# A Mamba layer and an expert layer on one core: head and tail written out on their own, masked scores in two buffers, half of a unit's scaled additions a slot later

## The chip, the cores and the metric

One core of a Trainium2 chip. The metric is device microseconds of one execution. The profile names TensorE PE (its weight loads PEld), VectorE DVE, ScalarE ACT, GpSimd POOL and SyncE SP; all DMAs of this kernel are issued from the SP queue.

## What is computed

Input is 4 sequences (batches) of 512 tokens with 512 features, float32. Per batch:

```python
proj = layernorm(x) @ in_proj_w.T          # gate 8192 | x 8192, B 1024, C 1024 | dt 128
xBC = silu(causal_conv4(proj_xBC) + conv_b)
dt = softplus(dt + dt_bias);  dA = -exp(A_log) * dt
cum = cumsum(dA within a chunk)            # the kernel's chunks are 128 tokens
y = within a chunk: (C @ B.T) * exp(cum_i - cum_j) * dt  applied to x,
    plus across chunks: (C * exp(cum)) @ carried state,  plus D * x
g = y * silu(gate); g = g * rsqrt(mean(g*g per group) + eps) * norm_w
x1 = x + layernorm(g @ out_w.T)
f = layernorm(x1) @ base_w.T + base_b + 2 * (two of 8 experts' low-rank products, softmax weights)
out = x1 + layernorm(f)
```

There are 8 groups of 16 heads of 64; B and C belong to a group.

## The kernel before

A unit is one group of one batch (32 units, batch by batch); a pair is two heads, 128 rows of x (8 pairs to a unit, 256 in all, numbered q). The program is one list of slots, from -20 to 270, written out by hand for each engine: in slot k an engine does its steps for the pairs k-1 to k+2 in a fixed order, and waits on semaphores for what it needs. Each engine works through its own list in order.

In the steady slot k PE does: `project("x", k+2)` (twelve products of 128x128 by 128x512), `within(k)` (the scores applied to x, into bank `pY`), `turn(k+1)` (transposes into `pW`; it waits for `state_ok` of `advance(k)`), then steps of other work, `output(k-1)` (twelve products with the split output weights, into the four banks `pO`), `across(k)`, `project("g", k+2)`, `carry(k+1)`. At pair 3 and 4 of a unit the next unit's B and C are projected; at pair 5 `score` makes C times B into `pY`, at pair 6 `turn_b` transposes B into it. Items of projections, transposes and small products take turns in two banks, `pA[n % 2]`; `bank_free(n)` waits for the reader of item n-2.

VectorE in slot k: `advance(k)` (the carried state), `scores(k+1)` (decays `S` times the masked scores `Gm`), at pair 6 `mask_score` for the next unit (it must wait until the last `scores` of the unit has read `Gm`), `skip(k)`, `scale_x(k+1)`, `convolve("x", k+2)` (three instructions), `inherit(k)` (writes `yi`), steps of other work, and at pair 0, last in the slot, the four `accumulate(u-1, c)`, which add a unit's output banks, scaled, to `acc`. ScalarE: `silu_gate`, `hi`, `decay_lag` and `decay` (the decays' subtraction and exponentials), `first_tap`, `silu`, and in the first pass `hi_o` and `hi_c`, which split raw weights into a high and a low part. GpSimd: `lo`, `lo_c`, `weigh_x`, `sum_y`, `gate`, `sum_squares` and the small roots.

In the first pass (slots up to 63) weights come raw from memory, are split, stored to scratch and loaded from there in later passes. The raw tiles go through eight places; SP loads in slot k those that are split in slot k+1.

A batch's dt goes through a softplus in three steps of VectorE: `soft_1`, `soft_2` (ScalarE's exponential ahead of it), `soft_3` (ScalarE's logarithm ahead of it); then `sum_decay` makes cumulative sums, which are stored to scratch (`store_cum`, `store_ec`) and read back, one row copied to all partitions, as `S` and `EC`. For batches 1 to 3 this lies in slots 48 to 56, 112 to 120 and 176 to 184, with `soft_3` in slots 50, 114 and 178; for batch 0 in slots -20 to -5, all ahead of the first pair. The closing layers of a batch (`stats_f`, `add_1`, `norm_f`, `turn_f`, `route`, `pick`, `weigh`, `turn_low`, `expert`, `add_base`, `scale_fo`, `add_x1`) are spread over slots of the next batch; those of the last batch lie in slots 258 to 270, four tiles one slot apart.

Of the kernel before, what the change touches and what calls it, by code (L numbers as in the profile page):

```python
# [8 lines left out]
ALU = mybir.AluOpType  # L9
# [29 lines left out]
SOFT = 11  # L39


def layer(nc, a, dr, out):

    with ExitStack() as ctx:
# [18 lines left out]
        Gm = sb("Gm", [P, CH, P])  # L63
# [34 lines left out]
        e = sb("e", [P, SEQ])  # L98
        va = sb("va", [P, SEQ])
        vb = sb("vb", [P, SEQ])  # L100
        vm = sb("vm", [P, SEQ])
# [24 lines left out]
        def sems(n, name):  # L126
# [7 lines left out]
        (par_in, ffn_in, ec_in, cum_out, ec_out, consts, item, tapped, tap, conved, silued, gated, turned, xdt_ok,  # L134
# [4 lines left out]
                "par_in ffn_in ec_in cum_out ec_out consts item tapped tap conved silued gated turned xdt_ok "  # L139
# [3 lines left out]
        (i_stat, i_var, i_step, i_rstd, x_norm, x_hi, x_copy, x_lo, z_ok, soft, soft_e, soft_ln, a_exp, dt_ok, dl_ok,  # L143
         cum_ok, neg_ok, cumT_ok, ecT_ok) = (
            sem(n) for n in (
                "i_stat i_var i_step i_rstd x_norm x_hi x_copy x_lo z_ok soft soft_e soft_ln a_exp dt_ok dl_ok "
                "cum_ok neg_ok cumT_ok ecT_ok").split())
        (f_stat, f_var, f_step, f_rstd, f_scaled, x1_ok, f_norm, f_xT, rout_ok, f_top, gap_ok, f_idx, idx_ok, ex_ok,
         f_w, low_ok, lowT_ok, fo_ok, fo_scaled, f_done) = (
            sem(n) for n in (  # L150
                "f_stat f_var f_step f_rstd f_scaled x1_ok f_norm f_xT rout_ok f_top gap_ok f_idx idx_ok ex_ok "
                "f_w low_ok lowT_ok fo_ok fo_scaled f_done").split())
# [4 lines left out]
        SLOTS = range(-20, NPAIR + 15)  # L157
# [4 lines left out]
        def b_slot(u):  # L162
            return XC * (u - 1) + 3 if u > 0 else -12

        def c_slot(u):
            return XC * (u - 1) + 4 if u > 0 else -11

        extra = {}
        for u in range(UNITS):
            extra[b_slot(u)] = ("b", u)  # L170
            extra[c_slot(u)] = ("c", u)
# [6 lines left out]
        BS = GROUPS * XC  # L178
        used = set(extra)

        def open_slot(k):
            while 0 <= k < NPAIR and k in used:
                k += 1
            used.add(k)
            return k
# [10 lines left out]
        for b in range(BATCH):  # L196
            last = b == BATCH - 1
            start = NPAIR + 2 if last else BS * (b + 1) + 3
            for t in range(CH):
                n = CH * b + t  # L200
                k = start + t if last else start + 5 * t
# [4 lines left out]
                k = k + 3 if last else open_slot(k + 3)  # L206
                place(k, n, "ft")
                k = k + 1 if last else open_slot(k + 1)
                place(k, n, "fr")
                place(k + 1, n, "weigh")  # L210
                k = k + 2 if last else open_slot(k + 2)
                place(k, n, "fl")
                k = k + 1 if last else open_slot(k + 1)
                place(k, n, "ff")
                place(k + 1, n, "f_out")
        for b in range(BATCH):
            for t in range(CH):
                n = CH * b + t
                k = -16 + t if b == 0 else open_slot(BS * (b - 1) + 34 + 4 * t)
# [4 lines left out]
                k = k + 1 if b == 0 else open_slot(k + 1)  # L224
# [4 lines left out]
            k = k + 4 if b == 0 else open_slot(k + 4)  # L229
            place(k, b, "pr")  # L230
            k = k + 1 if b == 0 else open_slot(k + 1)
            place(k, b, "pc")
            k = k + 1 if b == 0 else open_slot(k + 1)
            place(k, b, "pq")
            place(k + 1, b, "store_cum")
            assert k + 1 < (-2 if b == 0 else BS * b - 3), (k, b)


        item_at, conv_at, w_at = {}, {}, {}
        for k in SLOTS:  # L240
            if is_pair(k + 2):
                item_at["x", k + 2] = len(item_at)
                conv_at["x", k + 2] = len(conv_at)
                w_at["x", k + 2] = len(w_at)
            if extra_of(k):
                item_at[extra_of(k)] = len(item_at)
                conv_at[extra_of(k)] = len(conv_at)
                w_at[extra_of(k)] = len(w_at)
            for step in ("pd", "pt", "pr", "pc", "pq", "ff", "fl", "fr", "ft"):
                if k in at[step]:  # L250
                    item_at[step, at[step][k]] = len(item_at)
            if is_pair(k + 2):
                item_at["g", k + 2] = len(item_at)
                w_at["g", k + 2] = len(w_at)
# [13 lines left out]
        for k in SLOTS:  # L268
            for which, step in ((2, "ff"), (1, "add_1"), (0, "f_stats")):
                if k in at[step]:  # L270
                    f_at["stats", which, at[step][k]] = len(f_at) + 1

# [1157 lines left out]
```

## Time and profile before

| | |
|---|---|
| runs shown | 3425.79, 3435.41, 3434.5 us; median 3434.5 |
| the profiled execution | 3443.3 us; span of its instructions 3441.4 |
| PE | 3300.6 us busy, 96% of the span |
| VectorE, ScalarE, GpSimd | 2416.5, 2616.7, 1822.2 us busy |
| mean granted TensorE clock | 0.985 |
| DMA | 696.33 MB, mean 202 GB/s |

Busy time of PE is that of pipelined instructions. A line of an engine in the timeline gives start, duration, engine, line of the code, operation and operands, the number of instructions merged in it, and in brackets the idle time before it with what ended it.

### The profile page before, as it was taken

The page shows a single profiled execution, that of the slowest core. Times are in us where ns is not written, and L with a number is a line of the kernel's source. Part 1 is how long each engine was busy: PE and PEld are TensorE (multiplying, and loading weights), DVE is VectorE, ACT ScalarE, POOL GpSimd, SP SyncE. Part 2 cuts the span into 40 slices and gives each one's busy share as a digit, 9 for nine tenths or more (in the row PEclk, how much of TensorE's full clock was granted, in tenths as well). Part 3 has the DMA queues.
Part 4 walks back from the last instruction along what each step waited for, and adds up shares of the span by engine and source line. Part 5 has one row for each costly group of instructions (what it writes and reads, how often), then busy time and mean ns, then how long its engine had stood idle before and what let it go on. Part 6 is the DMA issues. An engine that isn't in the chain of part 4 may idle for free. (4 is left out here: it accounts for less than half of the span.)

```text
span 3441.4 us, 58494 instructions
## 1 busy us (share of the span) xinstructions
PE 3300.6 (96%) x19408; PEld 2696.3 (78%) x19408; DVE 2416.5 (70%) x4143; ACT 2616.7 (76%) x5071; POOL 1822.2 (53%) x1612
## 2 busy tenths in 40 slices
PE   5999999989999999999999999999999999999995
PEld 3787888877887787887888777887888878788883
DVE  4677677777677776767667777668667777666664
ACT  3999988879877777777877776777777777777781
POOL 1677777767555444544444444545444544444443
PEclk8999999999999999999999999999999999999997
DMA  3777777767655555555665555565556555565651
GB/s 148 261 270 265 244 262 260 266 228 256 239 196 183 181 193 202 188 192 177 202 203 199 180 189 184 203 205 190 188 192 203 188 189 184 178 199 197 200 175 36
DMA packets 240168, 696.33 MB, mean 202 GB/s; under 512 B 29952, under 2 KB 67072, under 8 KB 239744
## 3 DMA queue, kind: packets, MB, share of 16 engines
q1 hardware_dynamic: 239872, 692.60, 59.2%
q8 instruction: 160, 2.62, 0.3%
q14 instruction: 136, 1.11, 0.1%
HBM read 577.13 MB, written 115.34 MB: 201 GB/s over the span
## 5 line engine op out<-in xcount | busy, mean ns | idle before, releaser
L539 PE MATMUL pA<-xT,Wc 128*128 128x512 f32 x6912 | 1742.0, 401 | 14.3 <-DVE conv L951 10.2
L539 PEld LDWEIGHTS pA<-xT,Wc 128*128 128x128 f32 x6912 | 1262.1, 189 | 268.7 <-issue 13.0
L605 PE MATMUL pO<-Wo,gT 128*128 128x512 f32 x3072 | 784.8, 404 | 12.8 <-issue 12.5
L951 DVE SCALAR_TENSOR_TENSOR conv<-pA,par,conv 128x511 f32<-128x511 f32 (+2 forms) x960 | 716.2, 746 | 59.8 <-ACT conv L754 37.0
L605 PEld LDWEIGHTS pO<-Wo,gT 128*128 128x128 f32 x3072 | 571.5, 191 | 144.6 <-issue 24.7
L1295 POOL TENSOR_TENSOR y<-y,yi 128x384 f32<-128x384 f32 x256 | 266.8, 1042 | 716.2 <-DVE yi L1017 716.1
L795 ACT ACTIVATE S<-S,tok 128x128 f32<-128x128 f32 x2048 | 627.8, 389 | 8.3
L1280 POOL TENSOR_TENSOR xw<-xdt,tok 128x384 f32<-128x384 f32 x256 | 215.5, 842 | 523.1 <-DVE xdt L999 523.1
L986 DVE TENSOR_TENSOR S<-S,Gm 128x1024 f32<-128x1024 f32 x256 | 473.1, 1848 | 0.0
L779 ACT ACTIVATE sgate<-pA 128x512 f32<-128x512 f32 x256 | 151.5, 592 | 416.8 <-POOL y L1300 409.5
L1304 POOL TENSOR_TENSOR gT<-y,gT 128x512 fp32r<-128x512 f32 x256 | 382.6, 1495 | 107.6 <-ACT gT L834 100.9
L1017 DVE TENSOR_TENSOR yi<-pW,EC 128x384 f32<-128x384 f32 x256 | 142.4, 556 | 368.0 <-PE pW L575 318.5
L1300 POOL TENSOR_TENSOR y<-y,sgate 128x512 f32<-128x512 f32 x256 | 334.3, 1306 | 37.3 <-POOL y L1295 0.9
L772 ACT ACT_TABLE_LOAD x257 | 329.7, 1283 | 4.7
L801 ACT ACT_TABLE_LOAD x255 | 327.2, 1283 | 4.6
L1313 POOL TENSOR_TENSOR ssq<-ssq,sq 128x512 f32<-128x512 f32 x224 | 320.6, 1431 | 0.1
L564 PEld LDWEIGHTS pY<-S,xdt 128*64 128x64 f32 x4096 | 219.1, 136 | 112.3 <-issue 69.1
L1007 DVE SCALAR_TENSOR_TENSOR y<-hsT,par,pY 128x512 f32<-128x512 f32 x256 | 190.7, 745 | 161.0 <-PE pY L564 161.0
L564 PE MATMUL pY<-S,xdt 128*64 128x128 f32 x4096 | 280.1, 279 | 21.4 <-DVE Gm L960 21.4
L802 ACT ACTIVATE S<-S 128x1024 f32<-128x1024 f32 x256 | 267.3, 1044 | 0.0
L974 DVE SCALAR_TENSOR_TENSOR prev<-prev,cdec,pW 128x64 f32<-128x64 f32 x1024 | 242.1, 278 | 18.1
L754 ACT ACTIVATE conv<-pA,par 128x512 f32<-128x512 f32 x320 | 243.8, 762 | 13.2 <-PE pA L539 11.1
(141 smaller groups left out, 3446.1 us busy)
## 6 DMA issues: line engine op xcount, KB each, us to landing
Wc<-scratch_wc SPq DMA_DIRECT2D x432, 512.0 KB, 5.8
S<-scratch_cum SPq DMA_DIRECT2D x256, 512.0 KB, 4.3
Wo<-scratch_wo SPq DMA_DIRECT2D x192, 512.0 KB, 4.1
scratch_wc<-Wc SPq DMA_DIRECT2D x144, 512.0 KB, 6.3
EC<-scratch_ec SPq DMA_DIRECT2D x512, 96.0 KB, 2.9
scratch_wo<-Wo SPq DMA_DIRECT2D x64, 512.0 KB, 4.5
raw<-in_wc SPq DMA_DIRECT2D x73, 256.0 KB, 3.7
base<-in_wc SPq DMA_DIRECT2D x71, 256.0 KB, 3.8
```

Of the source, the lines that this page charges most:

```text
L539: mm = pe.matmul(pA[n % 2][:, :], Wc[:, w % NW, wl, k, :], xT[:, (u // GROUPS) % 2, xl, k, :], start=(m == 0), stop=(m == 3 * KT - 1))
L564: mm = pe.matmul(pY[h * HD:(h + 1) * HD, c * P:(c + 1) * P], xdt[:, q % 2, c * P + h * HD:c * P + (h + 1) * HD], S[:, q % 3, h, c, :], sta ...
L605: mm = pe.matmul(pO[c][:, :], gT[:, gl, c * P:(c + 1) * P], Wo[:, q % NO, wl, :], start=(p == 0 and m == 0), stop=(p == XC - 1 and m == 2))
L772: act.activation(dst, conv[:, t % 2, :], ACT.Silu).then_inc(silued, 1)
L795: last = act.activation(S[:, q % 3, h, c, :], S[:, q % 3, h, c, :], ACT.Relu, bias=tok[:, b % 2, g, NEG, j:j + 1])
L801: act.activation(cdec[:, q % 4, :, :], cdec[:, q % 4, :, :], ACT.Exp, scale=-1.0).then_inc(cdec_ok, 1)
L802: act.activation(S[:, q % 3, :, :, :].rearrange("p h c i -> p (h c i)"), S[:, q % 3, :, :, :].rearrange("p h c i -> p (h c i)"), ACT.Exp, ...
L951: ins = dve.scalar_tensor_tensor(out=conv[:, t % 2, s:], in0=pA[n % 2][:, 0:SEQ - s], scalar=tap_of(kind, q, TAPS - 1 - s), in1=conv[:, t ...
L986: dve.tensor_tensor(S[:, q % 3, :, :, :].rearrange("p h c i -> p h (c i)"), S[:, q % 3, :, :, :].rearrange("p h c i -> p h (c i)"), Gm[:, ...
L1300: pool.tensor_tensor(y[:, q % 2, :], y[:, q % 2, :], sgate[:, q % 2, :], ALU.mult).then_inc(g_ok, 1)
L1304: pool.tensor_tensor(gT[:, 1, :], y[:, q % 2, :], gT[:, 0, :].bitcast(F32), ALU.subtract).then_inc(g_lo, 1)
L1313: pool.tensor_tensor(ssq[:, :], ssq[:, :], sq[:, :], ALU.add).then_inc(ss_sum, 1)
```

## The change

Eight things change.

1. *Head.* The slots below 0 are gone; each engine gets a written-out list for batch 0. The four tiles' steps are interleaved, their transposes and dt products go to the banks `pO`, `pW` and `pY` as well (`bank_of`, `behind`), ScalarE makes the copies `xnT` for batch 0, each load of parameters has its own semaphore, and the softplus's VectorE steps stand ahead of the convolutions, beside the projections of B, C and the first x.
2. *Masked scores.* `Gm` has two buffers, and `mask_score` goes ahead of `scores` in its slot.
3. *Scaled additions.* `accumulate(u-1, 2)` and `(u-1, 3)` move to the next slot, behind `scores`.
4. *Softplus.* Ten VectorE steps instead of twelve; the addition of `vm` to the logarithm goes to GpSimd (`add_ln`), last of its work on that slot's pair. The four scratch tiles are gone: it works in the input tiles of the same batch, in `acc`.
5. *Raw loads* are issued in the slot whose weights they carry, not one earlier.
6. *Last pairs.* In the last two slots `across` goes ahead of `output`; VectorE takes the last two sums of squares; the ones product goes ahead of the last `output`, which tells of each bank on its own (`o_last`).
7. *Tail.* The last batch's four tiles are written out interleaved; `expert` is cut into `expert_base` and `expert_low`; the last tile's residual addition is done by VectorE; its input loads come in slots 248 to 251.
8. In `soft_3`, `vm` is made from `vb` ahead of `tok`, not from `tok`.

```diff
-        Gm = sb("Gm", [P, CH, P])
+        Gm = sb("Gm", [P, 2, CH, P])
...
-        SLOTS = range(-20, NPAIR + 15)
+        SLOTS = range(NPAIR + 1)
...
+        for key, bank in (
+                (("pt", 0), pO[0]), (("pt", 1), pO[1]), (("pd", 0), pW), (("pt", 2), pO[2]), (("pd", 1), pY),
+                (("pt", 3), pO[3]), (("pd", 2), pW), (("pd", 3), pY), (("b", 0), None), (("c", 0), None),
+                (("x", 0), pO[1]), (("pc", 0), pY), (("pr", 0), pO[0]), (("pq", 0), pW), (("g", 0), pO[2]),
+                (("x", 1), pO[3]), (("g", 1), None)):
+            add_item(key, bank)
...
                     for n in range(NRAW, len(raw_at)):
-                        if raw_slot[n] == k + 1:
+                        if raw_slot[n] == k:
                             load_raw(n)
...
# PE, head
+                turn_x(0)
+                turn_x(1)
+                pe.wait_ge(wdt_in, 16)
+                dt_product(0)
+                turn_x(2)
+                dt_product(1)
+                turn_x(3)
+                dt_product(2)
+                dt_product(3)
+                project("b", 0)
+                project("c", 0)
+                project("x", 0)
+                sum_decay("pc", 0)
+                sum_decay("pr", 0)
+                turn_cum(0)
+                project("g", 0)
+                project("x", 1)
+                pe.wait_ge(neg_ok, 1)
+                score(0)
+                project("g", 1)
+                pe.wait_ge(cumT_ok, 1)
+                turn(0)
+                turn_b(0)
+                project("x", 2)
+                carry(0)
...
# PE, slots
+                    if k >= NPAIR - 2 and is_pair(k):
+                        across(k)
+                    if k == NPAIR:
+                        sum_squares(u - 1)
                     if is_pair(k - 1):
                         output(k - 1)
-                    if is_pair(k):
+                    if k < NPAIR - 2:
                         across(k)
...
# PE, tail
+                expert_base(LAST)
+                turn_f(LAST + 2)
+                route(LAST + 2)
+                turn_low(LAST)
+                expert_low(LAST)
+                turn_f(LAST + 3)
+                route(LAST + 3)
+                expert_base(LAST + 1)
...
# ScalarE, end of the head
+                silu("x", 1)
+                copy_bt(0)
+                decay_lag(0)
+                decay(0)
+                decay_lag(1)
+                decay(1)
+                hi_o(0)
...
# VectorE, slots
                     if is_pair(k):
                         advance(k)
+                    if p == SCORE + 1 and u + 1 < UNITS:
+                        mask_score(u + 1)
                     if is_pair(k + 1):
                         scores(k + 1)
-                    if p == SCORE + 1 and u + 1 < UNITS and k >= -2:
-                        mask_score(u + 1)
+                    if k > XC and p == 1:
+                        accumulate(u - 1, 2)
+                        accumulate(u - 1, 3)
                     if is_pair(k):
                         skip(k)
...
+                    if k > NPAIR - 2:
+                        sum_squares(k - 1)
...
-                    if 0 < k <= NPAIR and p == 0:
-                        for c in range(CH):
-                            accumulate(u - 1, c)
+                    if k > 0 and p == 0:
+                        accumulate(u - 1, 0)
+                        accumulate(u - 1, 1)
...
# VectorE, softplus
                 def soft_3(b):
-                    dve.wait_ge(soft_ln, b + 1)
-                    dve.tensor_add(va[:, :], va[:, :], vm[:, :]).then_inc(soft, 1)
+                    dve.wait_ge(soft_m, b + 1)
+                    dve.wait_ge(soft, at + 6)
+                    dve.tensor_mul(va, va, vb).then_inc(soft, 1)
...
# GpSimd
+                def add_ln(b):
+                    _, va, _, vm = soft_tiles(b)
+                    pool.wait_ge(soft_ln, b + 1)
+                    pool.tensor_tensor(va, va, vm, ALU.add).then_inc(soft_m, 1)
...
-                    if is_pair(k - 1) and p != 0:
+                    if is_pair(k - 1) and p != 0 and k < NPAIR - 1:
                         sum_squares(k - 1)
+                    if k in at["soft_3"]:
+                        add_ln(at["soft_3"][k])
```

## Rows read from the trace of the kernel before

**Rows 1.** The page: busy time, granted clock in 40 slices, costliest group

```profile
PE 3300.6 (96%) x19408; PEld 2696.3 (78%) x19408; DVE 2416.5 (70%) x4143; ACT 2616.7 (76%) x5071; POOL 1822.2 (53%) x1612
...
PEclk8999999999999999999999999999999999999997
...
L539 PE MATMUL pA<-xT,Wc 128*128 128x512 f32 x6912 | 1742.0, 401 | 14.3 <-DVE conv L951 10.2
```

**Rows 2.** Windows: length, busy time of PE, PEld, DVE, ACT, POOL, clock, DMA

```profile
100.00:120.00 20.00, 20.00 (x123) 16.39 (x123) 13.72 (x24) 19.30 (x39) 15.66 (x12) 1.00 0.61 195
...
896.00:3300.00 2404.00, 2367.34 (x14062) 1937.64 (x14061) 1719.99 (x2932) 1808.47 (x3522) 1160.41 (x1056) 1.00 0.57 193
...
3390.00:3442.00 52.00, 30.04 (x92) 17.50 (x92) 30.77 (x113) 5.47 (x13) 14.17 (x28) 0.73 0.05 21
```

**Rows 3.** Waits of PE, 100 to 3350 us: total, times, longest

```profile
PE pW L550 <- DVE prev L974: 30.0, 24, 4.9
PE pY L564 <- DVE Gm L960: 21.4, 27, 1.4
```

**Rows 4.** Timeline of the head, all engines

```profile
10.18 0.69 DVE L1040 BATCH_NORM_STATS2 i_stats<-acc 128x6 f32<-128x512 f32 x1 [9.18 <-DMA par<-in_params]
...
28.84 4.36 PE L539 MATMUL pA<-xT,Wc 128*128 128x512 f32 x12 [2.01 <-DVE xT L1058]
...
55.58 0.69 DVE L1109 TENSOR_TENSOR vm<-tok,a_b 128x512 f32<-128x512 f32 x1
...
56.32 2.08 PE L659 MATMUL pA<-vm,rest 128*128 128x512 f32 x2 [15.24 <-DVE vm L1109]
...
62.76 0.37 SPq L425 DMA_DIRECT2D scratch_cum<-vb  x1
...
69.79 2.45 ACT L795 ACTIVATE S<-S,tok 128x128 f32<-128x128 f32 x8
...
75.40 5.46 PE L539 MATMUL pA<-xT,Wc 128*128 128x512 f32 x12 [3.90 <-DVE conv L951]
...
87.75 1.09 PE L564 MATMUL pY<-S,xdt 128*64 128x128 f32 x16
```

**Rows 5.** DMA issues, 0 to 90 us: times, KB each, us to landing

```profile
acc<-in_x SPq DMA_DIRECT2D x4, 256.0 KB, 3.4
```

**Rows 6.** Timeline of VectorE, slot 70: the masking behind the scores

```profile
986.30 0.69 DVE L960 TENSOR_TENSOR Gm<-pY,mask 128x512 f32<-128x512 f32 x1
```

**Rows 7.** Timeline of VectorE, slot 64: a unit's four scaled additions

```profile
919.33 2.73 DVE L1034 SCALAR_TENSOR_TENSOR acc<-pO,rv,acc 128x512 f32<-128x512 f32 x4 [1.47 <-issue]
```

**Rows 8.** Timelines of VectorE, GpSimd and PE in slots 50, 51 and 114

```profile
732.26 1.39 DVE L1096 TENSOR_TENSOR va<-va,vb 128x512 f32<-128x512 f32 x1
...
738.50 1.64 DVE L1109 TENSOR_TENSOR vm<-tok,a_b 128x512 f32<-128x512 f32 x1
...
731.77 1.33 POOL L1295 TENSOR_TENSOR y<-y,yi 128x384 f32<-128x384 f32 x1 [3.12 <-DVE yi L1017]
...
743.17 1.08 PE L550 MATMUL pW<-ident,hsT 128*128 128x128 f32 x4 [4.91 <-DVE prev L974]
...
1576.03 0.69 DVE L1109 TENSOR_TENSOR vm<-tok,a_b 128x512 f32<-128x512 f32 x1
```

**Rows 9.** Timelines of SP and ScalarE: raw loads, and a split

```profile
705.78 0.61 SPq L366 DMA_DIRECT2D base<-in_wo  x1
...
716.64 0.71 ACT L821 ACTIVATE Wo<-raw,par 128x512 fp32r<-128x512 f32 x1
```

**Rows 10.** Timeline of the tail, all engines

```profile
3373.93 0.56 DVE L1017 TENSOR_TENSOR yi<-pW,EC 128x384 f32<-128x384 f32 x1 [7.14 <-PE pW L575]
...
3379.57 5.46 PE L605 MATMUL pO<-Wo,gT 128*128 128x512 f32 x12 [5.68 <-issue]
...
3387.77 2.73 DVE L1034 SCALAR_TENSOR_TENSOR acc<-pO,rv,acc 128x512 f32<-128x512 f32 x4 [1.46 <-POOL rv L1290]
...
3412.08 4.03 PE L699 MATMUL pA<-base,xnT 128*128 128x512 f32 x8
```

More of the change, by code:

```diff
@@ L38 @@
 SCORE = 5
-SOFT = 11
+SOFT = 9
 def layer(nc, a, dr, out):
@@ L194, in place @@
                 at[step][k] = n
-        for b in range(BATCH):
-            last = b == BATCH - 1
-            start = NPAIR + 2 if last else BS * (b + 1) + 3
+        for b in range(BATCH - 1):
             for t in range(CH):
                 n = CH * b + t
-                k = start + t if last else start + 5 * t
+                k = BS * (b + 1) + 3 + 5 * t
                 place(k - 3, n, "f_load")
@@ L239, in layer, with add_item @@
-        item_at, conv_at, w_at = {}, {}, {}
+            assert k + 1 < BS * b - 3, (k, b)
+        item_at, bank_of, behind, conv_at, w_at = {}, {}, {}, {}, {}
+        ring, latest = [pA[0], pA[1]], []
+        def add_item(key, bank=None):
+            if bank is None:
+                bank = ring[0]
+                ring.reverse()
+            n = len(item_at)
+            item_at[key] = n
+            bank_of[n] = bank
+            behind[n] = next((m for m, other in reversed(latest) if other is bank), None)
+            latest.append((n, bank))
+            if key[0] in ("x", "b", "c"):
+                conv_at[key] = len(conv_at)
+            if key[0] in ("x", "b", "c", "g"):
+                w_at[key] = len(w_at)
@@ L1205, in _ @@
                 dve.wait_ge(consts, 6)
-                dve.wait_ge(par_in, 64)
+                stats_x(0)
+                stats_x(1)
+                norm_x(0)
+                stats_x(2)
+                norm_x(1)
+                stats_x(3)
+                norm_x(2)
+                dve.wait_ge(bias_in, 16)
+                bias_dt(0)
+                norm_x(3)
+                lo_x(0)
+                bias_dt(1)
+                lo_x(1)
+                bias_dt(2)
+                bias_dt(3)
+                soft_1(0)
+                lo_x(2)
+                lo_x(3)
+                soft_2(0)
+                soft_3(0)
+                copy_cum(0)
+                copy_cumT(0)
+                dve.wait_ge(par_in, 16)
+                convolve("b", 0)
+                convolve("c", 0)
+                convolve("x", 0)
+                mask_score(0)
+                convolve("x", 1)
+                scale_x(0)
+                scores(0)
+                lo_o(0)
                 for k in SLOTS:
@@ L1347, in _ @@
                                    base=0, pattern=[[1, P]], channel_multiplier=-1).then_inc(consts, 1)
+                for n in range(CH):
+                    root_x(n)
+                for n in FIRST[0:3]:
+                    lo_c(n)
+                add_ln(0)
+                for n in FIRST[3:] + brought[-2]:
+                    lo_c(n)
+                weigh_x(0)
                 for k in SLOTS:
```

437 lines of the change are left out of this document (296 added, 141 removed).

## The prediction

> **What bounds the kernel now.** I read the page's header first [rows 1]: TensorE (PE) is busy in 96% of the span, but its granted clock is 8 or 7 tenths in the first and last slice and full in between. So the middle is bound by PE and only a wait that PE itself feels is worth anything there, while head and tail are chains. The windows say the same stage by stage [rows 2]: from 896 to 3300 us PE is busy 2367.34 of 2404.00 us; from 3390 on 30.04 of 52.00, at a granted 0.73. In the head it sits idle for 15.2 us at one stretch [rows 4]. Then the waits that end PE's idle time between 100 and 3350 us [rows 3]: 30.0 us for `prev` (`turn` waits for `advance`) and 21.4 us, 27 times, for `Gm` (`within` waits for `mask_score`). These two are nearly all of it. A steady slot of the pair loop is 11.25 us, read from the spacing of the first `within` products.
>
> **The change, part by part.**
>
> *Head* [rows 4, 5]. Before: statistics at 10.18, held by the wait for all four parameter loads; first projection at 28.84; last softplus step at 55.58; sums stored at 62.76; decays read at 69.79; first `within` product at 87.75. After: a tile's statistics wait for its own load only, which was issued at 0.80 and lands 3.4 later, so at 4.2. Between first statistics and first projection lay 18.7 us, in which each tile's transposes and dt products took turns in two banks; with seven banks and all four tiles interleaved I keep 17, so the first projection starts at 21. The dt products are done by 19 and the softplus then needs its 12.1 us (44.17, its first step just ahead of the rows shown, to 56.3), until 31: it is covered by three projections (B, C, x0) at 4.36 each, until 34. Before, PE idled 15.2 us for it. Were that cover gone, those 12 us would come back. Two decay sums (2.1), the transposes (1.1) and one copy (0.7) make the store 38 instead of 62.76. Store to read took 7.0, so the decays are there at 45. Meanwhile PE has g0, x1, the scores, g1, two sets of transposes, x2 and the first `carry`: 4 x 3.2 + 1 + 1.2 + 0.8, until 53. ScalarE works in the order written: it copies `Bt` after the transposes, near 49.5, then subtracts (2.45 + 0.2), loads the table and takes the exponentials (2.5), and VectorE multiplies (1.2): 56.4. That is 31.3 us less than 87.75. Bounds: if store to first product stays 25.0 us as it was, 63, a gain of 25; if the projections run at the 3.02 us that one takes on average (1742.0 us for 6912 products, twelve to a projection [rows 1]), about 52.5, a gain of 35; if they run at the 5.46 seen at 75.40, near 64. Against this stands a debt: ScalarE still owes the second pair's decays (3.9) when the first `within` starts, which before were already done, and in the first slots it is busy 19.30 of 20 us [rows 2], so the debt is repaid slowly. I take 3 of it. **Head: -28, from -20 to -34.**
>
> *Masked scores* [rows 3, 6]. `mask_score` (0.69) stood behind `scores`, as `Gm` had one buffer. It now comes first. `score` ends 0.9 us after `carry`; `advance` (1.3) starts at the end of `carry`, so `mask_score` ends 2.1 us after it, while PE still has a projection of 2.9 behind `score`: 3.8. The 21.4 us go. The scores that are pushed back 0.7 us are for the next slot's `within`, 11 us away, and what follows on VectorE starts when it did. Bounds: 0 (VectorE arrives late anyway) and 21.4. **-20, from -15 to -21.4.**
>
> *Scaled additions* [rows 7]. The four cost 2.73 us at the end of every eighth slot, and `advance` follows at once. But `turn` did not wait there: its waits lie in other slots, and from 919.33 on VectorE works without a gap until the end of the next slot's `inherit`, so moving 1.37 us past `advance` and `scores` leaves `skip` and all behind it where they were. `output` reads the banks in order, c=2 and c=3 some 1.4 us later, when they are free. **0, from -3 to +3.**
>
> *Softplus of batches 1 to 3* [rows 8]. `soft_2` keeps five steps. `soft_3` falls from six to four, but the addition to the logarithm goes to GpSimd (POOL), behind that slot's `sum_y`, `gate` and `sum_squares`, and VectorE waits for it with `lo_o` and the next slot's `advance` behind it; for that `advance` PE already waited 4.91 us at 743.17. Batch 1: POOL starts `sum_y` at 731.77; four operations at 1.0 to 1.3 and their gaps make 5.1, so VectorE resumes at 736.9. Its four steps run beside POOL's `lo` and three `lo_c`, so I price them as the rows in company with POOL (1.39 and 1.64, mean 1.52): 736.9 + 4 x 1.52 = 743.0 against 740.1 before, +2.9. Batches 2 and 3 have only `lo` left on POOL: by the same reckoning VectorE resumes at 1574.4, and 1.39 + 3 x 0.69 bring it to 1577.9 against 1576.7, +1.2 each. **+5, from +1 (half of it absorbed) to +10 (PE's clock falls in the longer gap).**
>
> On such pairs the Trainium skill (SBUF — State Buffer, Who interferes with whom) says that a VectorE instruction with two SBUF inputs and a GpSimd one that reads SBUF exclude each other, and that the later waits for the whole of the other. By that rule batch 1's four steps would take 4 x (0.69 + 1.27) = 7.8 instead of 6.1 us, an estimate, and the sum below would be -54. The trace agrees that they slow each other, 0.69 alone against 1.39 to 1.64, but on no row by the whole of a POOL operation.
>
> *Raw weights on the SP queue* [rows 9]. In the first 61 slots the raw tiles are loaded in the slot that splits them, not in the one before. The load used at 716.64 was issued at 691.66, just ahead of the rows shown; a slot later is 705.78. With 4 to 7 us to landing it is there 4 to 7 us before its use. The later splits of a slot have more room. **0.**
>
> *Tail* [rows 10]. `across` now goes ahead of `output` in the last two slots. `within` of the last pair slips 1.6 us (`output` moves ahead of `carry`), but `yi` comes at 3368.7 instead of 3373.93. The last two sums of squares leave POOL for VectorE, so `lo` follows `gate` at once, and the ones product goes ahead of the last `output`, which starts at 3375.2 instead of 3379.57. At 5.46 us it ends at 3380.7; the additions follow bank by bank, the last at 3381.5 instead of 3390.5: -9 (-6 if `lo` is late, -10 at 4.39 us). From the first statistics the four tiles took 51.0 us to the end, the first base products at 3412.08, 21.7 in. In the new order they start 16 in, ahead of their low-rank half: 16 + 4 x 3.7 + two tiles' transposes, copy and routing (3.5 each) + 4 x 1.3 = 43, less 2 for overlap, and 5.9 for the last tile's addition, moments, scaling, sum and store: 47. **-4; tail -13, from -8 to -17.**
>
> **Sum.** -28 - 20 + 0 + 5 + 0 - 13 = -56. The profiled execution took 3443.3 us (span 3441.4), so 3387; the three runs shown have a median of 3434.5, 8.8 less, so **3378.5**. Its own range, with not all terms at one end, is 3364 to 3393.
>
> **Rivals.**
> 1. *ScalarE and the DMA engines give back the head.* In the first slots ScalarE is 96% busy [rows 2]; if the head only moves ScalarE's splitting of weights out of the old head into the first pass, PE waits for it there. Half of the head's gain lost: 3378.5 + 15 = 3393, with a spread of 8. For it: 19.30 of 20. Against: PE was 100% busy in the same window.
> 2. *The chains run better than priced*: head -34, tail -17, masked scores -21, softplus +2: -70, so 3364. For it: projections that follow each other closely run at 3.0.
> 3. *The second buffer doesn't do what it says*: VectorE arrives late at `mask_score`, and 20 us stay: 3399. Against it: `advance` starts at the end of `carry` in most slots.
> 4. *Slower: the raw loads arrive too late.* Place: ScalarE's splits in the first 61 slots. Above (56 + 10) / 61 = 1.1 us of PE waiting per slot it decides; loads that land 2 us after their use would cost 122 and give 3500. For it: SP issues in order and its loads stand behind waits for PE and VectorE. Against: the 4 to 7 us of room.
>
> **Chances.** Forecast 0.62; rival 1 0.17; rival 2 0.13; rival 3 0.04; rival 4 0.04 (a quarter of it within the bound). The range takes in rivals 1 and 2 and leaves out rival 4 and the ends of 1 and 3: 3358 to 3401. About 0.3%, 10 us, is what a measurement of this kernel can tell from no change. Rivals 1 to 3 are all faster by more; so faster 0.94, same 0.03, slower 0.03.
>
> **What would show it.** First `within` product near 56 us (52 to 64) and a first slot longer than the old 14.5; no PE wait for `Gm`, against 21.4; PE's three waits in the slots after `soft_3` longer by 1 to 3 us, with VectorE idle about 5 us before it, released by POOL; the same eighth slots (12.15 us); the last scaled addition some 15 us after the last `within`, and about 47 us from the first closing statistics to the end. The prediction is wrong if ScalarE waits for raw loads in the first pass, if PE's slots there are longer than 11.25 us without extra work, or if the span from first to last `within` doesn't shrink by about 10 to 15 us.

## The result, and the profile after

| | before | after |
|---|---|---|
| median of the runs, us | 3434.95 (3425.79 to 3435.56) | 3379.91 (3379.13 to 3383.83) |
| the profiled execution, its span, us | 3443.3, 3441.4 | 3383.83, 3380.9 |
| mean granted TensorE clock | 0.985 | 0.989 |

The ratio is 0.9848, with a 95% interval of 0.983 to 0.9866: 55 us less by the medians, 60.5 by the two profiled spans. The profiled executions took 8.4 and 3.9 us more than their kernels' medians, so a row below can hold what only that execution did.

From the page of the changed kernel, busy times and the granted clock in 40 slices; they answer to [rows 1]:

```profile
PE 3290.5 (97%) x19408; PEld 2690.6 (80%) x19408; DVE 2391.2 (71%) x4134; ACT 2615.3 (77%) x5073; POOL 1815.4 (54%) x1613
...
PEclk8999999999999999999999999999999999999998
```

Waits of PE from 60 to 3300 us (total, times, longest); beside [rows 3], the one for `Gm` is gone, and that for `prev` grew:

```profile
PE pW L596 <- DVE prev L1148: 34.0, 21, 7.0
PE pO L655 <- issue: 4.2, 11, 1.0
PE pA L585 <- DVE conv L1125: 2.2, 4, 1.3
```

Timeline of the head (start, duration, engine, line, operation; in brackets the idle time before it), beside [rows 4]: first statistics at 3.66, first projection at 17.93, decay sums at 29.29 behind 1.32 us of idle PE, store at 32.61, decays read at 43.82, first `within` at 50.05:

```profile
3.66 0.69 DVE L1217 BATCH_NORM_STATS2 i_stats<-acc 128x6 f32<-128x512 f32 x1 [2.67 <-DMA acc<-in_x]
...
17.93 7.32 PE L585 MATMUL pA<-xT,Wc 128*128 128x512 f32 x24 [3.42 <-DVE xT L1238]
...
29.29 1.12 PE L713 MATMUL pY<-acc,mask 128*128 128x512 f32 x2 [1.32 <-DVE acc L1282]
...
32.61 0.37 SPq L451 DMA_DIRECT2D scratch_cum<-acc  x1
...
43.82 2.45 ACT L908 ACTIVATE S<-S,tok 128x128 f32<-128x128 f32 x8
...
50.05 1.97 PE L610 MATMUL pY<-S,xdt 128*64 128x128 f32 x16 [3.59 <-DVE S L1160]
```

Timeline of the softplus of batch 1 in slots 50 and 51, beside [rows 8]. VectorE stands 5.14 us behind POOL's addition (L1579), its first step takes 1.75 us, PE waits 7.04 us for `prev`, and the projection behind that wait takes 4.82 us:

```profile
689.67 1.30 POOL L1579 TENSOR_TENSOR acc<-acc 128x512 f32<-128x512 f32 x1
690.92 1.29 POOL L1558 TENSOR_TENSOR gT<-y,gT 128x512 fp32r<-128x512 f32 x1
691.01 1.75 DVE L1275 TENSOR_TENSOR acc<-acc 128x512 f32<-128x512 f32 x1 [5.14 <-POOL acc L1579]
...
699.53 1.09 PE L596 MATMUL pW<-ident,hsT 128*128 128x128 f32 x4 [7.04 <-DVE prev L1148]
700.27 4.82 PE L585 MATMUL pA<-xT,Wc 128*128 128x512 f32 x12
```

Timeline of the tail, beside [rows 10]. `across` of pair 254 waits 2.68 us for `xdt`; the last `within` is at 3317.45, the ones product at 3325.94, the last `output` at 3327.67 (5.22 us), the last scaled addition at 3332.93:

```profile
3311.59 1.27 PE L621 MATMUL pW<-CT,prev 128*128 128x128 f32 x6 [2.68 <-DVE xdt L1173]
...
3317.45 1.09 PE L610 MATMUL pY<-S,xdt 128*64 128x128 f32 x16
...
3325.94 1.87 PE L669 MATMUL pW<-ones,ssq 128*128 128x1 f32 x8 [3.30 <-DVE ssq L1386]
3327.67 5.22 PE L655 MATMUL pO<-Wo,gT 128*128 128x512 f32 x12
...
3332.93 0.75 DVE L1211 SCALAR_TENSOR_TENSOR acc<-pO,rv,acc 128x512 f32<-128x512 f32 x1 [0.28 <-PE pO L655]
```

Where the 60.5 us of the two spans lie, read from the start of each slot's first `within` product in both traces:

| stretch | predicted | measured |
|---|---|---|
| to the first `within` | -31.3 | -37.7 |
| slot 0 (14.47, now 17.45 us) | +3 | +3.0 |
| slots of pair 5 (423.28, now 399.93 in sum) | -20 | -23.4 |
| slots of pair 1 (378.50, now 380.26 in sum) | 0 | +1.8 |
| slots 50, 51, 114, 115, 178 and 179 | +5 | +11.1 |
| slots 19, 27, 34 and 42 | 0 | -4.8 |
| slot 254 (7.74, now 10.72) and from the last `within` to the end (76.68, now 63.47) | -13 | -10.2 |

The rows add up to -60.2.

### The profile page after: what moved, and what is told of

It reads as the page before. It is cut to its first block, busy times and chain, and to the rows that moved or that the text cites. A ratio compares the mean times of both kernels' runs of the same rounds, so it can differ in the third digit from the quotient of the medians.

```text
span 3380.9 us, 58506 instructions
## 1 busy us (share of the span) xinstructions
PE 3290.5 (97%) x19408; PEld 2690.6 (80%) x19408; DVE 2391.2 (71%) x4134; ACT 2615.3 (77%) x5073; POOL 1815.4 (54%) x1613
## 3 DMA queue, kind: packets, MB, share of 16 engines
q14 instruction: 136, 1.11, 0.1%
## 4 chain that ended last, share of the span: by engine, by line
PE 89%; DVE 7%; issue 2%; ACT 1%; POOL 1%; DMA 0%; DVEq 0%; POOLq 0%; SPq 0%; ACTq 0%
PE pA L585 42%; PE pO L655 20%; PE pY L610 7%; PE pW L621 5%; PE pW L634 4%; PE pW L596 4%; PE pA L756 1%; PE pY L679 1%; DVE conv L1125 1%; PE pW L669 1%; DVE wf L1362 1%; DVE prev L1148 1%; PE pO L756 0%; ACT S L908 0%; DVE acc L1266 0%
## 5 line engine op out<-in xcount | busy, mean ns | idle before, releaser
L1125 DVE SCALAR_TENSOR_TENSOR conv<-pA,par,conv 128x511 f32<-128x511 f32 x954 | 711.4, 746 | 43.8 <-ACT conv L867 21.2
L1160 DVE TENSOR_TENSOR S<-S,Gm 128x1024 f32<-128x1024 f32 x256 | 449.4, 1756 | 5.4 <-ACT S L915 5.4
L1558 POOL TENSOR_TENSOR gT<-y,gT 128x512 fp32r<-128x512 f32 x256 | 374.0, 1461 | 106.2 <-ACT gT L947 99.3
L1143 DVE COPY prev<-pW 128x128 f32<-128x128 f32 x256 | 73.7, 288 | 248.9 <-PE pW L634 248.6
```

Source lines behind the costliest of these rows:

```text
L1125: ins = dve.scalar_tensor_tensor(out=conv[:, t % 2, s:], in0=bank_of[n][:, 0:SEQ - s], scalar=tap_of(kind, q, TAPS - 1 - s), in1=conv[:, t ...
L1160: dve.tensor_tensor(S[:, q % 3, :, :, :].rearrange("p h c i -> p h (c i)"), S[:, q % 3, :, :, :].rearrange("p h c i -> p h (c i)"), Gm[:, ...
L1558: pool.tensor_tensor(gT[:, 1, :], y[:, q % 2, :], gT[:, 0, :].bitcast(F32), ALU.subtract).then_inc(g_lo, 1)
```

## Experiments

Times are medians of a version's runs; the changed kernel has 3379.91, and the kernel before had 3434.2 to 3438.5 beside the runs below. Differences of a slot are against the trace of the changed kernel, except for e2, which stands against that of the kernel before.

**The head: wait for all parameters** (e8_wait_params)

```diff
+                dve.wait_ge(wdt_in, 16)    # and bias_in, a_in, par_in
                 stats_x(0)
```

> The changed kernel, with the first statistics waiting for all four parameter loads, as in the kernel before. There they were at 10.18 us, in the changed kernel at 3.66. Theory: the head is one chain from the first statistics to the first within product, so this one moves from 50.05 to about 56.5 and the time is 6 to 8 us longer (the parameters are now loaded behind two raw tiles, so they may land later than 10.2): 3386 to 3388. Rival: ScalarE's debt (its decays and splits, which set the first slots) is worked off meanwhile, and the first slots give half of it back: 3383.

3390.78 us (3390.16 to 3391.65). First statistics at 11.70 instead of 3.66 (the parameters now land behind two raw tiles), first `within` at 57.96: 8.04 us in, 7.91 out. Slot 0 is 17.51 us beside 17.45. So the head is one chain from the first statistics, the later start is paid in full, and the first slots give nothing back. By the medians the time is 10.9 us longer, more than expected. The first `within` behind the changed kernel's own head comes at 48.85 to 50.37 us in other traces (e3, e4, e6, e9, e11), which covers about 1 us of the other 3; the rest is not placed.

**The head: no cover for the softplus** (e7_no_cover)

```diff
+                sum_decay("pc", 0)
+                sum_decay("pr", 0)
+                turn_cum(0)
                 project("b", 0)
                 project("c", 0)
                 project("x", 0)
-                sum_decay("pc", 0)
-                sum_decay("pr", 0)
-                turn_cum(0)
```

> The changed kernel, with PE's decay sums and their transposes of batch 0 ahead of the first three projections instead of behind them, so that nothing covers the softplus in the head. Theory of the prediction: 12 us of softplus come back, less what the store of the sums gains by no longer standing behind x0: the first within product at 58 to 62 us instead of 50.05, and the time 8 to 12 us longer, 3388 to 3392. Rival: the head is set by ScalarE and the DMA engines (splitting of weights, store and read back of the sums), not by PE: first within product within 3 us of 50.05, and no change of the time.

3392.55 us (3390.03 to 3393.34), and the first `within` at 57.94. Timeline of its head:

```profile
27.47 2.08 PE L713 MATMUL pY<-acc,mask 128*128 128x512 f32 x2 [13.19 <-DVE acc L1282]
...
32.64 0.37 SPq L451 DMA_DIRECT2D scratch_cum<-acc  x1
```

PE idles 13.19 us ahead of the sums, which then take 2.08 and 1.92 us instead of 1.12 and 1.02, so the store is where it was (32.64 beside 32.61). What comes later is the work of PE that the idle time should have held. The theory holds, though both numbers lie just past its ranges: 57.94 is under 58, and 3392.55 is over 3392.

**Masked scores alone, on the kernel before** (e2_before_two_gm)

```diff
+                    if p == SCORE + 1 and u + 1 < UNITS and k >= -2:
+                        mask_score(u + 1)          # Gm[:, u % 2], waits for scores of unit u - 2
                     if is_pair(k + 1):
                         scores(k + 1)
-                    if p == SCORE + 1 and u + 1 < UNITS and k >= -2:
-                        mask_score(u + 1)
```

> The kernel before, with only the masked scores in two buffers and made ahead of the decays' masking. Theory of the prediction, as the trace after has it: PE's 27 waits for Gm (21.4 us) go, the slots of pair 5 shrink by 23 us in sum, so about 3412 us beside the 3434.9 of the kernel before; if slots 19, 27, 34 and 42 shrink here too (4.8 us together), they belong to this part, otherwise to another. Rival: the gain came from elsewhere in the change (VectorE earlier for another reason), and the edit alone gives under 8 us: over 3427.

3417.93 us (3413.99 to 3418.73), ratio 0.9948 (0.9934 to 0.9962): 17 us less, by the interval 13 to 23. By the trace the slots of pair 5 shrink by 23.4 us in sum (1.48 each at first, 1.14 in the rest of the first pass, 0.78 later), just as in the changed kernel. Slots 27 and 34 shrink too (0.89, 1.11), 19 hardly (0.26), and 42 grows by 0.63.

**Two buffers, old order** (e3_old_order)

```diff
                     if is_pair(k + 1):
                         scores(k + 1)
+                    if p == SCORE + 1 and u + 1 < UNITS:
+                        mask_score(u + 1)          # two buffers stay
```

> The changed kernel, with two buffers of masked scores, but made behind the decays' masking as in the kernel before. Theory: the second buffer only permits the order; what PE gains is the 1.2 us of scores that mask_score no longer stands behind. So PE's waits for Gm are back, near 21 us, and the time is 3400 to 3404 us. Rival: it is the wait for the buffer to be free that held mask_score, and the buffer alone keeps the gain: within 3 us of 3379.9.

3401.77 us (3400.53 to 3404.23). The waits of PE in its trace:

```profile
PE pY L610 <- DVE Gm L1134: 11.7, 20, 0.9
```

The time meets the theory, the trace only in part: the slots of pair 5 grow by 13.2 us, not 23. The buffer by itself keeps a little, since `mask_score` no longer waits for the `scores` ahead of it on its own engine: it started 0.10 us after their end before, and 0.08 us ahead of their end here, some 0.2 us per unit. And slots 13, 21 and 29, 1.48 us longer before, stay short here. The other larger differences between these two traces (1.4 and 1.5 us in slots 80 and 144, -1.1 in slot 137, 2.6 behind the last `within`) come and go between executions, as told at the end. So 13 of the 21.9 us between the medians are placed in the slots of pair 5; the rest is not.

**Scaled additions together again** (e4_additions_back)

```diff
-                    if k > XC and p == 1:
-                        accumulate(u - 1, 2)
-                        accumulate(u - 1, 3)
@@
-                        accumulate(u - 1, 0)
-                        accumulate(u - 1, 1)
+                        for c in range(CH if k < NPAIR else 2):
+                            accumulate(u - 1, c)
```

> The changed kernel, with all four scaled additions at the end of the first slot of a unit again. Theory of the prediction: moving two of them is worth nothing, 0 within 3 us; the second slots of the units together were 1.75 us longer than in the kernel before, so undoing the move should give 0 to 2 us back: 3378 to 3380 us. Rival: the move hides 1.37 us in each of 31 units, and undoing it costs up to 42 us (the first slots, or those after them, grow by over 0.5 us each).

3379.88 us (3378.29 to 3380.80). The slots of pair 1 give back 1.5 us in sum; 1.07 of it lies in slot 137, which is as short in e7, e9 and e11, where the move stays. The move is worth nothing.

**Raw weights a slot earlier** (e5_raw_earlier)

```diff
                     for n in range(NRAW, len(raw_at)):
-                        if raw_slot[n] == k:
+                        if raw_slot[n] == k + 1:
                             load_raw(n)
```

> The changed kernel, with the raw weights of the first 64 pairs loaded one slot earlier, as in the kernel before. Theory of the prediction: their loads have room either way, so no change: within 1 us of 3379.9, and no wait of ScalarE on a raw load in either. Rival: slots 19, 27, 34 and 42, which were 0.9 to 1.5 us shorter each than in the kernel before (4.8 together), owe this to the later loads (SP's queue is then free for the loads that stand behind them): they grow again, and the time is 4 to 5 us longer.

3382.55 us (3381.57 to 3385.35). Slots 27 and 42 grow by 0.31 and 0.83 us, 19 and 34 by 0.00 and 0.12: 1.3 of the 4.8, so neither holds whole.

**The softplus's addition on VectorE** (e1_add_ln_on_vector)

```diff
-                    dve.wait_ge(soft_m, b + 1)     # POOL's add_ln, which goes
+                    dve.wait_ge(soft_ln, b + 1)
+                    dve.tensor_add(va, va, vm).then_inc(soft_m, 1)
+                    dve.wait_ge(soft_m, b + 1)
```

> The changed kernel, with the addition to the softplus's logarithm on VectorE instead of POOL (batches 0 to 3). Theory: in the changed kernel VectorE stands 5.14, 5.12 and 5.13 us behind POOL in the slots of soft_3 (50, 114 and 178), PE then waits 7.04, 3.63 and 3.42 us for prev one slot later, and its next projection runs at a lower granted clock (4.6 to 4.8 us instead of 3.0). Without POOL these waits fall to at most the 4.91, 2.29 and 2.53 us that they were in the kernel before, and the projection behind them recovers in part: 7 to 13 us less than the changed kernel, about 3370 us. Rival: the loss lies in soft_2 and in the other early steps, or VectorE's fifth operation eats the gain: within 2 us of the changed kernel's 3379.9.

3371.49 us (3368.88 to 3373.43), 8.4 less. Timelines of VectorE and PE in the same slots as above:

```profile
685.63 0.68 DVE L1274 TENSOR_TENSOR acc<-acc 128x512 f32<-128x512 f32 x1
686.34 1.39 DVE L1277 TENSOR_TENSOR acc<-acc 128x512 f32<-128x512 f32 x1
...
691.05 1.50 DVE L1290 TENSOR_SCALAR tok<-acc 128x512 f32<-128x512 f32 x1
...
695.58 0.63 PE L596 MATMUL pW<-ident,hsT 128*128 128x128 f32 x4 [3.24 <-DVE prev L1148]
695.96 3.02 PE L585 MATMUL pA<-xT,Wc 128*128 128x512 f32 x12
```

VectorE goes on without a gap and ends one operation more 5.0 us sooner (692.55 beside 697.51); PE waits 3.24 instead of 7.04 us, and its next projection takes 3.02 instead of 4.82. Slots 51, 115 and 179 shrink by 5.93, 3.36 and 4.44: the theory.

**The softplus spread over slots** (e10_softplus_spread, e12_softplus_beside; both with the edit of e1)

```diff
-            place(k + 2, b, "soft_2")              # five steps
-            place(k + 3, b, "soft_3")              # five steps
-            k = open_slot(k + 4)
+            for i in range(5):                     # e10: 2, 1, 1, 3, 3 steps
+                place(k + 2 + i, b, "soft_%d" % (i + 2))
+            k = open_slot(k + 7)
```

In e12 the steps go to `k + 2`, `k + 5`, `k + 6` and `k + 7` (2, 2, 3, 3), and `open_slot(k + 8)` follows.

> The changed kernel, with the addition to the softplus's logarithm on VectorE and the ten VectorE steps of batches 1 to 3 that stood in two slots spread over five (2, 1, 1, 3 and 3 steps); everything behind them starts three slots later. Theory: with the addition on VectorE PE still waits 16.3 us for prev in the six slots of soft_2 and soft_3 (4.32, 3.24, 2.74, 1.82, 2.64 and 1.57), since VectorE has more work in these two slots than fits beside PE's; in the other slots it idles 3 to 5 us of 11 to 14. Spread out, under 5 us of these waits remain and the granted clock does not fall behind them: 10 to 16 us less than the 3371.5 of that version, about 3358. Rival: any step at a slot's end delays advance, whatever idle time the slot has elsewhere; then 15 slots pay 0.7 to 1.5 us each and the time is 3365 to 3375.

3362.54 us (3361.47 to 3364.56), ratio to before 0.9789 (0.9776 to 0.9802): 9 us less than e1. Its waits of PE from 60 to 3280 us:

```profile
PE pW L596 <- DVE prev L1148: 17.4, 21, 2.4
```

Slots 50, 114 and 178 fall to 12.11, 11.25 and 11.25 us (17.69, 14.07 and 15.35 in e1). Slots 52 and 53 take back 1.90 and 3.40, their fellows in the other two batches 0.4 to 0.5 each. Between theory and rival: spread steps are cheaper, not free.

> The version with the softplus on VectorE spread over slots, with none of its steps in the two slots in which VectorE also convolves the next unit's B and C (2 steps one slot after soft_1, then 2, 3 and 3 steps in the fourth to sixth slot). Theory: in the version before, PE waits 1.84 and 1.99 us for prev in slots 52 and 53 (0.4 and 1.3 in the other two batches), behind the steps that stood in slots 51 and 52, and runs its next job at a lower clock once; slots 53 to 55 have 4 us of idle VectorE time each. So these waits go: 4 to 8 us less than 3362.5, 3355 to 3358. Rival: the slots that take the steps over pay for them (the wait is made by what stands at a slot's end, whichever slot it is): within 2 us of 3362.5.

3362.45 us (3360.95 to 3363.75). The wait of 1.84 us in slot 52 goes, but the one in slot 53 is 2.80 us instead of 1.99, and in slot 58 `output` starts behind 1.88 us of idle PE that no releaser explains: the time is the rival's. Both versions beat the changed kernel by 17 us.

**The tail: early `across` in the last slot alone** (e6_across_last_only)

```diff
-                    if k >= NPAIR - 2 and is_pair(k):
+                    if k >= NPAIR - 1 and is_pair(k):
                         across(k)
```

> The changed kernel, with across ahead of output in the last slot alone, not in the last two. Theory: in slot 254 across waits 2.68 us for xdt of the last pair ahead of the output that could have run (the slot was 2.98 us longer than in the kernel before); with the old order there, slot 254 is 2 to 3 us shorter and the rest of the tail as it was: about 3377.5 us. Rival: the early across of pair 254 pays for itself, as the last pair's chain waits for its result; then the slot gets shorter, and the way from the last within product to the end (63.45 us) longer by as much: 3379.9.

3380.61 us (3379.82 to 3383.95): the rival. Slot 254 is 7.75 us again, but from the start of slot 254 to the ones product it takes 19.14 us, beside 19.21.

**The tail: last sums of squares as before** (e11_last_squares_back)

```diff
                     if is_pair(k - 1):
                         output(k - 1)
@@
-                    if 0 < k < NPAIR and p == 0:
+                    if k > 0 and p == 0:           # ones product behind the last output
                         sum_squares(u - 1)
```

The last two additions to `ssq` are on POOL again, too.

> The changed kernel, with the last two sums of squares on POOL again and the ones product behind the last output instead of ahead of it (across stays ahead of output in the last two slots). Theory of the prediction, from the trace after: the last output could start at 3325.4 instead of 3327.7 us, ends 2 us earlier, but the ones product (1.87), the mean and the root (1.6) and four additions of 0.75 then come behind it: the last scaled addition ends about 20 us after the last within product instead of 16.2, and the time is 3 to 5 us longer, 3383 to 3385. Rival: POOL's sum of squares fits in while PE runs the output, and the output that starts earlier pays for the ones product behind it: within 1.5 us of 3379.9.

3381.61 us (3378.55 to 3388.54). Timeline of its tail; the last `within` is at 3312.98:

```profile
3321.12 4.36 PE L655 MATMUL pO<-Wo,gT 128*128 128x512 f32 x12 [2.96 <-issue]
3325.32 0.95 PE L669 MATMUL pW<-ones,ssq 128*128 128x1 f32 x8
...
3327.94 2.73 DVE L1209 SCALAR_TENSOR_TENSOR acc<-pO,rv,acc 128x512 f32<-128x512 f32 x4 [1.47 <-POOL rv L1540]
```

The last addition ends 17.7 us after the last `within`, beside 16.2: by the trace this part of the rewrite is worth 1.5 us, not 4. The `output` that starts sooner here is also quicker (4.36 beside 5.22), and so is the ones product behind it (0.95 beside 1.87).

**The tail: base products late again** (e9_base_late)

```diff
-                expert_base(LAST)
                 turn_f(LAST + 2)
                 route(LAST + 2)
                 turn_low(LAST)
+                expert_base(LAST)
                 expert_low(LAST)                   # tiles 1 to 3 alike
```

> The changed kernel, with each closing tile's base products right before its low-rank product again, behind the transposes of the routing, instead of ahead of them. Theory of the prediction: of the 51.0 us that the four closing tiles took before, the order of the products saved about 4 (47.3 after); undone, the four tiles take 49 to 52 us and the time is 2 to 4 us longer: 3382 to 3384. Rival: the closing is bound by VectorE's chain of sums, moments and scalings, not by PE's order: within 1 us of 3379.9, and the gain came from the base products of the first tile alone or from the additions of the last unit being earlier.

3381.81 us (3381.15 to 3382.97). From the first closing statistics to the end: 49.3 us, beside 47.3 in the changed kernel and 50.1 in e1, whose closing has the changed kernel's order. The difference is no larger than that of one order with itself. What parts the traces is the clock of the first base products, here of the changed kernel, of e1 and of e9:

```profile
3348.12 3.60 PE L756 MATMUL pO<-base,xnT 128*128 128x512 f32 x8
```

```profile
3335.47 5.36 PE L756 MATMUL pO<-base,xnT 128*128 128x512 f32 x8
```

```profile
3348.90 5.08 PE L756 MATMUL pO<-base,xnT 128*128 128x512 f32 x8
```

The granted clock over them is 1.00, 0.67 and 0.71. The changed order has five traces with 3.60 (changed kernel, e4, e6, e7, e8), whose closing takes 47.2 to 47.4 us, and five with 5.3 to 5.5 (e1, e3, e5, e10, e12), which take 50.0 to 50.1. Beside the latter e9 is 0.8 us shorter. So no saving by the order of the products shows, as the rival has it, with one trace of e9 to go by; the medians' 1.9 us is not placed.

## Why the prediction was right, and where its terms were off

The forecast was 3378.5 and the median is 3379.91; the total is closer than its terms, whose errors partly cancel.

*Head: -28 predicted, -34.7 measured; the mechanism right, the size too small.* Two steps were priced too dear: 17 us kept between first statistics and first projection (14.3 measured), and 4.36 us for each covering projection (24 products in 7.32 us, so 3.66, and 2.88 for x0); with them the store was put at 38 (32.61). Taking the durations of the old head for the new one was the cause: there PE worked between long pauses. One step was priced too cheap: the softplus took 14.3 us on VectorE (14.97 to 29.23), not 12.1, so that it ends behind the third projection (27.97), not ahead of it; hence PE's 1.32 us of idle time. That the chain starts with the statistics, and that the projections cover the softplus, e8 and e7 show: 7.9 us each at the first product when undone. The 3 us on slot 0 came as predicted, but from the order of the list more than from a debt that is paid off slowly. ScalarE's split of the output weights stands behind the second pair's decays, VectorE waits for it, and `advance` and so PE (3.23 and 2.39 us) stand behind VectorE, as its timeline in the changed kernel shows:

```profile
53.14 0.75 DVE L1115 SCALAR_TENSOR_TENSOR Wo<-raw,par,Wo 128x512 fp32r<-128x512 f32 x1 [3.15 <-ACT Wo L934]
53.81 0.28 DVE L1143 COPY prev<-pW 128x128 f32<-128x128 f32 x1
```

It is not a backlog, since 8 us more of time in e8 don't shorten it; that moving the split would remove it was not tried. Rival 1 falls: the first slots give back 3 us, not half of the head's gain.

*Masked scores: -20 predicted, -23.4 measured.* Right, and e2 has the same 23.4 in the slots of pair 5 by itself. The wait rows of 21.4 left out little; rival 3 falls. e3 adds that the order, not the buffer, brings most of it in those slots; the buffer is what permits the order.

*Scaled additions: 0 predicted, +1.8 measured, and 0.0 by e4's median.* Right.

*Softplus: +5 predicted, +11.1 measured; this term was too small.* The delay itself was priced well. VectorE's wait for POOL was predicted at 5.1 us and is 5.14, 5.12 and 5.13; the four steps of batch 1 at 6.1 us and they take 6.5 (1.75, 1.64, 1.65 and 1.48). The Trainium skill's rule on shared SBUF access (SBUF — State Buffer, Who interferes with whom) gave 7.8 in the prediction's estimate; no step took 0.69 + 1.27 = 1.96, so the sum by the rows is the nearer. VectorE's delay reaches PE as 7.04, 3.63 and 3.42 us of waiting instead of 4.91, 2.29 and 2.53: 4.4 more, about the +5 forecast.

What the sum left out comes behind that wait. In batches 2 and 3 PE's next projection now runs at a lower clock (4.59 and 5.27 us), where it did not before (3.02 and 3.01); in batch 1 it ran low before already (4.45, now 4.82). Batches 1 and 2 in the kernel before (timeline of PE, beside [rows 8]):

```profile
743.91 4.45 PE L539 MATMUL pA<-xT,Wc 128*128 128x512 f32 x12
...
1578.08 0.63 PE L550 MATMUL pW<-ident,hsT 128*128 128x128 f32 x4 [2.29 <-DVE prev L974]
1578.47 3.02 PE L539 MATMUL pA<-xT,Wc 128*128 128x512 f32 x12
```

Batch 2 in the changed kernel, where the granted clock over the projection is 0.63:

```profile
1529.56 0.63 PE L596 MATMUL pW<-ident,hsT 128*128 128x128 f32 x4 [3.63 <-DVE prev L1148]
1529.95 4.59 PE L585 MATMUL pA<-xT,Wc 128*128 128x512 f32 x12
```

That was put at the far end of the range (+10) and belonged in the sum. Slots 50, 114 and 178 also wait 0.4 to 0.6 us longer for `prev` each, which no run explains. And a part of the 11.1 is luck: 3.7 of it, in slots 178 and 179, are steps of the clock that the trace of e4 does not have (below), while slot 114 was 1.5 us longer in the trace before than in that of e2, which has the same softplus. Six other traces with the changed softplus (e4, e5, e7, e8, e9, e11) spend 106.8 to 108.5 us in the six slots, the two with the old one 100.1 and 98.9, so 7 to 10 us is the fairer figure. e1 closes the case from the other side: without the wait for POOL 8.4 us come back, and the six slots take 96.0, less than before the change.

*Raw loads: 0 predicted.* Rival 4 falls: in the changed kernel ScalarE waits for no raw load. Slots 19, 27, 34 and 42 were 4.8 us shorter, which no term foresaw. What the prediction left out is another load on the same queue, that of `S`. ScalarE's waits for it in the whole trace (total, times, longest), in the kernel before and in e5:

```profile
ACT cdec L790 <- DMA S<-scratch_cum: 10.0, 7, 4.1
```

```profile
ACT cdec L903 <- DMA S<-scratch_cum: 1.8, 4, 0.8
```

The changed kernel has no such row. Before, the waits in slots 18, 26, 34 and 42 were 1.70, 1.34, 1.01 and 0.92 us. In e5 they are back with 0.24, 0.56 and 0.76 in slots 18, 27 and 42, and 27 and 42 grow. In e2, with the old loads, slots 18, 26 and 42 have 1.43, 0.38 and 1.61 and slot 34 none: 27 and 34 shrink there, 19 hardly, and 42 grows. So these slots follow the landing of `S`. The raw loads' slot is worth 1.3 of the 4.8 (e5); why `S` lands earlier beyond that stays open.

*Tail: -13 predicted, -10.2 measured.* 47.3 us from the first closing statistics to the end met the predicted 47, against 51.0 before, but that is luck of the clock: half of the traces with this closing take 50 (listed under e9), and the old one takes 51.0 and, in e2, 52.2. So the -4 is 1 to 2 us where the clock is low, and the order of the products, which the prediction gave as a reason, shows no part in it. From the last `within` to the end of the last scaled addition it was 25.8 us (3364.72 to 3390.50, [rows 10]) and is 16.2; with 2.98 for slot 254, put at 1.6, that is -6.6 where -9 was predicted. e11 shows that the sums of squares and the ones product bring only 1.5 of it, since an earlier `output` pays for most of the ones product behind it. By subtraction the rest lies with `across` ahead of `output` in slot 255, which brings `yi` 2.4 us after the start of the last `within` (3319.89) instead of 9.2; that part was not undone by itself, and so stays an inference. The loss in slot 254 costs nothing (e6): the chain of the last pair is as long either way.

Of the prediction's signs, PE's three waits behind `soft_3` grew by 2.1, 1.3 and 0.9 us (1 to 3 said), and the stretch from first to last `within` shrank by 9.6 us, at the lower edge of the "about 10 to 15" below which the prediction called itself wrong. No run undoes change 8, or the tail's moved residual addition, by itself.

## What to carry to other kernels

An operation moved from a full engine to an idle one is worth its own time there only if nothing waits for it: here 0.7 us of VectorE's work on POOL stood behind three other POOL operations and cost 5.1 us of VectorE, and PE's wait and lower clock behind it; ask what is queued ahead of the moved step and who stands still meanwhile. Where a burst of work makes the bound engine wait, spread it over slots in which the engine that does it idles, and expect a part of the waits to reappear there. A wait that ends last is worth its row in the chain of waits, but price the work around a shortened gap by rows of dense stretches, since the same products were nearly twice as slow behind long pauses.

## What the runs showed of the hardware that was not expected

The same code at the same place runs at different clocks in different executions. Slot 178 of the changed kernel (first two rows) and of e4 (last two), which differ only in the additions, timelines of PE:

```profile
2343.34 1.09 PE L596 MATMUL pW<-ident,hsT 128*128 128x128 f32 x4 [2.65 <-DVE prev L1148]
2344.08 5.47 PE L655 MATMUL pO<-Wo,gT 128*128 128x512 f32 x12
```

```profile
2342.47 0.63 PE L596 MATMUL pW<-ident,hsT 128*128 128x128 f32 x4 [2.55 <-DVE prev L1148]
2342.85 3.02 PE L655 MATMUL pO<-Wo,gT 128*128 128x512 f32 x12
```

Windows over these two outputs (length, busy time of the five engines, granted clock, DMA share, GB/s):

```profile
2344.00:2349.50 5.50, 5.50 (x17) 4.35 (x16) 3.74 (x6) 4.14 (x5) 0.84 (x1) 0.51 0.50 197
```

```profile
2342.80:2346.00 3.20, 3.20 (x18) 2.68 (x17) 3.17 (x5) 3.15 (x4) 0.85 (x1) 1.00 0.93 348
```

After idle times of 2.65 and 2.55 us, one `output` ran at 1.2 GHz, the other at 2.4. Slots 80 and 144 (idle 2.38 us) take either about 14.7 or about 16.2 us in traces of either kernel's loop, and the closing of the tail 47.3 or 50.1, by whether its first base products take 3.60 or about 5.4 us. So a profiled span of this kernel carries some steps of 1.5 to 3 us that are not the code's, and a single slot's difference of that size is no finding unless other executions repeat it.
